# Returned expert rows: one plain transfer and one adding transfer into a buffer, then an add on VectorE, with new engine orders

### What is the reference?

```python
x = layernorm(x + attention(x))                 # 4 x 1024 tokens, width 256
shared = silu(x @ Ws_gate) * (x @ Ws_up) @ Ws_down
scores = softmax(x @ W_router)                  # 8 experts
topk_vals, topk_idx = top_k(scores, 2)
h = silu(x @ We_gate[e]) * (x @ We_up[e])       # for the two chosen experts e
routed = sum over the two of (h @ We_down[e]) * score
x = layernorm(x + routed + shared)
```

### What does the change do?

The first choice's rows of each tile come by a plain transfer on the SyncE queue into a buffer `yb`, laid over the routed weights, which are no longer read by then. The second choice's rows are added to this buffer by an adding transfer that GpSimd issues, and VectorE adds the buffer to `stream`. The engines' lists for tiles 4 to 7 are laid anew, the transposition of tile 4 stands one turn earlier in the routed loop, and the last tile is added, normalised and stored in two halves.

```diff
+        yb = [wr[:, j * TT * D:(j + 1) * TT * D].bitcast(F32).rearrange("p (b d) -> p b d", d=D) for j in range(TILES)]
+        UNITS = [(j, 0, TT) for j in range(TILES - 1)] + [(TILES - 1, 0, TT // 2), (TILES - 1, TT // 2, TT)]
+        y_pairs = y_rows[0:2 * TOKENS, :].rearrange("(b p c) d -> p b (c d)", p=P, c=2)
 # SyncE
+                for k in range(YBUF):
+                    sp.wait_ge(y_sent[k], 16 * len(range(k, MOST, YBUF)))
                 for j in range(TILES):
-                    sp.wait_ge(result_done, j + 1)
-                    sp.dma_start(flat[:, j * TT:(j + 1) * TT, :], result[j % 2]).then_inc(stored[j % 2], 16)
+                    sp.dma_start(yb[j], y_pairs[:, j * TT:(j + 1) * TT, 0:D]).then_inc(y_first[j], 16)
+                for u, (j, lo, hi) in enumerate(UNITS):
+                    sp.wait_ge(result_done, u + 1)
+                    sp.dma_start(flat[:, j * TT + lo:j * TT + hi, :], result[j % 2][:, lo:hi, :]).then_inc(stored[j % 2], 16)
 # TensorE, the routed loop (ScalarE's high and VectorE's low move likewise)
+                    if i == MOST - 1:
+                        front("T", EARLY)
                     if 1 <= i <= MOST:
                         hidden_turn(i - 1)
-                    if i == MOST:
-                        front("T", EARLY)
 # VectorE
-                    if t >= EARLY and t not in ADDED_FIRST:
-                        dve.wait_ge(y_second[t], 16)
                     dve.tensor_tensor(tokens(t), yP[:], tokens(t), ALU.add).then_inc(y_added, 1)
+                def add_last(half):
+                    t, lo, hi = UNITS[TILES - 1 + half]
+                    dve.wait_ge(down_full, t + 1 + half)
+                    dve.wait_ge(rows_added, TILES)
+                    dve.tensor_tensor(tokens(t)[:, lo:hi, :], yP[:, lo:hi, :], tokens(t)[:, lo:hi, :], ALU.add).then_inc(y_added, 1)
+                def add_rows(j):
+                    dve.wait_ge(y_second[j], 16)
+                    if j < TILES - 1:
+                        dve.wait_ge(y_added, j + 1)
+                    else:
+                        dve.wait_ge(sent, (LAST + 1) * rt.per["a_sent"])
+                    dve.tensor_tensor(tokens(j), yb[j], tokens(j), ALU.add).then_inc(rows_added, 1)
...
                 hidden_out(5, 0)
-                final_moments(0)
+                add_rows(0)
                 hidden_low(5, 0)
                 add_shared(4)
-                chunk(5, 1)
+                final_moments(0)
+                hidden_out(5, 1)
+                add_rows(1)
+                hidden_low(5, 1)
...
+                hidden_out(7, 2)
+                add_rows(7)
+                hidden_low(7, 2)
                 final_moments(6)
-                chunk(7, 2)
-                add_shared(7)
+                add_last(0)
                 final_moments(7)
+                add_last(1)
+                final_moments(8)
 # GpSimd
                 def add_second(j):
                     pool.wait_ge(y_first[j], 16)
-                    add_rows(j, 1, y_second)
+                    pool.dma_start(yb[j], y_pairs[:, j * TT:(j + 1) * TT, D:2 * D],
+                                   accum_op=ALU.add).then_inc(y_second[j], 16)
...
+                add_second(0)
+                add_second(1)
+                add_second(2)
                 rstd_of(0)
+                add_second(3)
+                rstd_of(1)
                 add_second(4)
+                add_second(5)
                 rstd_of(2)
                 add_second(6)
                 add_second(7)
+                for u in range(3, len(UNITS)):
+                    rstd_of(u)
```

More of the change, by code:

```diff
@@ L1368, in feed_forward @@
             sem(n) for n in ("fin_spread", "fin_pow", "fin_rstd", "result_done"))
-        ADDED_FIRST = (4, 5)
+        rows_added = sem("rows_added")
+        UNITS = [(j, 0, TT) for j in range(TILES - 1)] + [(TILES - 1, 0, TT // 2), (TILES - 1, TT // 2, TT)]
+        y_pairs = y_rows[0:2 * TOKENS, :].rearrange("(b p c) d -> p b (c d)", p=P, c=2)
         PIECES = ffn_pieces(*weights)
@@ L1432, in _ @@
                 flat = out.rearrange("b (t p) d -> p (b t) d", p=P)
+                for k in range(YBUF):
+                    sp.wait_ge(y_sent[k], 16 * len(range(k, MOST, YBUF)))
                 for j in range(TILES):
-                    sp.wait_ge(result_done, j + 1)
-                    sp.dma_start(flat[:, j * TT:(j + 1) * TT, :], result[j % 2]).then_inc(stored[j % 2], 16)
+                    sp.dma_start(yb[j], y_pairs[:, j * TT:(j + 1) * TT, 0:D]).then_inc(y_first[j], 16)
+                for u, (j, lo, hi) in enumerate(UNITS):
+                    sp.wait_ge(result_done, u + 1)
+                    sp.dma_start(flat[:, j * TT + lo:j * TT + hi, :], result[j % 2][:, lo:hi, :]).then_inc(stored[j % 2], 16)
                 for k in range(2):
-                    sp.wait_ge(stored[k], 16 * TILES // 2)
+                    sp.wait_ge(stored[k], 16 * sum(j % 2 == k for j, _, _ in UNITS))
             @block.tensor
@@ L1495, in project_down @@
                                      c == 0 and b % 2 == 0, c == SC - 1 and b % 2 == 1)
-                    if c == SC - 1:
-                        made.then_inc(down_full, 1)
+                        if c == SC - 1 and (b == TT - 1 or t == TILES - 1 and b == TT // 2 - 1):
+                            made.then_inc(down_full, 1)
                 def chunk(t, c):
@@ L1684, in _, with final_norm @@
                         row_high(i + 2)
-                def final_norm(j):
-                    act.wait_ge(fin_rstd, j + 1)
+                def final_norm(u):
+                    j, lo, hi = UNITS[u]
+                    act.wait_ge(fin_rstd, u + 1)
                     if j < 2:
@@ L1692, in final_norm @@
                         act.wait_ge(stored[j % 2], 16 * (j // 2))
-                    for b in range(TT):
+                    for b in range(lo, hi):
                         made = act.activation(result[j % 2][:, b, :], stream[:, j * TT + b, 0:D], ACT.Identity,
@@ L1702, in _ @@
                 chunk(5, 0)
-                final_norm(0)
                 chunk(5, 1)
@@ L1706, in _ @@
                 chunk(5, 2)
+                final_norm(0)
+                chunk(6, 0)
                 final_norm(1)
-                chunk(6, 0)
-                final_norm(2)
                 chunk(6, 1)
                 high("T", 7)
+                final_norm(2)
+                chunk(6, 2)
                 final_norm(3)
-                chunk(6, 2)
+                chunk(7, 0)
                 final_norm(4)
-                chunk(7, 0)
                 chunk(7, 1)
-                final_norm(5)
                 chunk(7, 2)
-                final_norm(6)
-                final_norm(7)
+                for u in range(5, len(UNITS)):
+                    final_norm(u)
             @block.vector
@@ L1863, in _, with final_moments @@
                         row_low(i + 2)
-                def final_moments(j):
-                    if j < EARLY or j in ADDED_FIRST:
-                        dve.wait_ge(y_second[j], 16)
-                    else:
-                        dve.wait_ge(y_added, j + 1)
-                    for b in range(TT):
+                def final_moments(u):
+                    j, lo, hi = UNITS[u]
+                    if j < TILES - 1:
+                        dve.wait_ge(rows_added, j + 1)
+                    else:
+                        dve.wait_ge(y_added, u + 1)
+                    for b in range(lo, hi):
                         made = dve.bn_stats(stats[:, b, :], stream[:, j * TT + b, 0:D])
                     link(made)
-                    for b in range(TT):
+                    for b in range(lo, hi):
                         made = dve.bn_aggr(moments[j % 2][:, b, :], stats[:, b, :])
@@ L1877, in final_moments @@
                         dve.wait_ge(fin_rstd, j - 1)
-                    dve.tensor_scalar(neg_mean[j % 2][:], moments[j % 2][:, :, 0], -1.0, 0.0, ALU.mult, ALU.add)
-                    dve.tensor_scalar(spread[j % 2][:], moments[j % 2][:, :, 1], rt.EPS, 0.0, ALU.add, ALU.add).then_inc(fin_spread, 1)
+                    dve.tensor_scalar(neg_mean[j % 2][:, lo:hi], moments[j % 2][:, lo:hi, 0], -1.0, 0.0, ALU.mult, ALU.add)
+                    dve.tensor_scalar(spread[j % 2][:, lo:hi], moments[j % 2][:, lo:hi, 1], rt.EPS, 0.0, ALU.add, ALU.add).then_inc(fin_spread, 1)
                 chunk(4, 0)
@@ L1885, in _ @@
                 hidden_out(5, 0)
-                final_moments(0)
+                add_rows(0)
                 hidden_low(5, 0)
                 add_shared(4)
-                chunk(5, 1)
+                final_moments(0)
+                hidden_out(5, 1)
+                add_rows(1)
+                hidden_low(5, 1)
                 low("T", 6)
+                hidden_out(5, 2)
                 final_moments(1)
-                chunk(5, 2)
+                hidden_low(5, 2)
+                add_rows(2)
+                hidden_out(6, 0)
```

(56 more changed lines are left out.)

### What does the profiler show before the change?

How to read it: one execution, slowest core, us unless ns; L and a number is a source line. 1 busy time by engine, 2 the same in 40 slices (tenths; PEclk the granted TensorE clock), 3 DMA queues, 4 the chain that set the end, 5 groups by cost and what they waited for, 6 DMA issues and landing times. The chain is left out here.

```text
span 2197.5 us, 46933 instructions
## 1 busy us (share of the span) xinstructions
PE 2138.6 (97%) x13589; PEld 1920.2 (87%) x13589; DVE 1606.4 (73%) x4579; ACT 1271.5 (58%) x2775; POOL 832.2 (38%) x1028
## 2 busy tenths in 40 slices
PE   8999999999999999999999999999999999889986
PEld 6899999988888899898898888888889998779985
DVE  5777777778777777777777777777787777665545
ACT  4555555655655556556555555656555565546644
POOL 5333333343333533343234533433335433054443
PEclk9999999999999999999999999999999999999998
DMA  3100100100000120100000201000001100234467
GB/s 114 49 19 19 38 20 15 39 20 21 20 20 16 35 65 20 34 20 16 19 21 20 74 20 39 21 21 20 16 20 45 35 5 1 79 105 123 122 126 158
DMA packets 99632, 93.02 MB, mean 42 GB/s; under 512 B 7657, under 2 KB 94969, under 8 KB 99289
## 3 DMA queue, kind: packets, MB, share of 16 engines
q1 hardware_dynamic: 84488, 64.28, 10.0%
q0 software_dynamic: 14928, 26.16, 4.7%
HBM read 66.34 MB, written 25.12 MB: 42 GB/s over the span
## 5 line engine op out<-in xcount | busy, mean ns | idle before, releaser
L1132 POOL TENSOR_SCALAR probs<-probs,inverse 128x128 f32<-128x128 f32 (+7 forms) x512 | 381.3, 747 | 768.5 <-DVE inverse L1050 767.9
L959 ACT ACTIVATE probs<-banks,shift 128x128 f32<-128x128 f32 (+7 forms) x512 | 379.3, 741 | 248.4 <-DVE shift L1044 244.5
L965 ACT ACTIVATE probsT_high<-turnP 128x512 fp32r<-128x512 f32 (+2 forms) x640 | 323.0, 532 | 182.9 <-PE turnP L886 178.2
L1054 DVE TENSOR_TENSOR probsT_low<-turnP,probsT_high 128x512 fp32r<-128x512 f32 (+2 forms) x640 | 375.0, 603 | 22.9 <-ACT probsT_high L965 20.2
L886 PE MATMUL turnP<-ident,probs 128*128 128x128 f32 x2304 | 339.5, 272 | 0.2 <-issue 0.2
L1041 DVE TENSOR_REDUCE row_max<-banks 128x1 f32<-128x128 f32 (+6 forms) x448 | 307.2, 686 | 0.2
L886 PEld LDWEIGHTS turnP<-ident,probs 128*128 128x128 f32 x2304 | 275.8, 140 | 30.5 <-issue 0.4
L803 PE MATMUL unitP<-probsT_high,v_low 128*128 128x512 f32 (+2 forms) x640 | 253.6, 396 | 4.0 <-DVE probsT_low L1054 3.2
L876 PE MATMUL banks<-kT_high,qT_high 128*128 128x512 f32 (+2 forms) x768 | 235.6, 361 | 7.6 <-issue 3.3
L803 PE MATMUL unitP<-probsT_high,v_high 128*128 128x512 f32 (+2 forms) x640 | 230.2, 360 | 0.0
L803 PE MATMUL unitP<-probsT_low,v_high 128*128 128x512 f32 (+2 forms) x640 | 230.1, 360 | 0.0
(11 more groups left out here) (275 smaller groups left out, 5174.9 us busy)
## 6 DMA issues: line engine op xcount, KB each, us to landing
x_stage<-x_disp SPq DMA_DIRECT2D x71, 129.0 KB
raw_wqk<-in_L_attn_w_q SPq DMA_DIRECT2D x64, 128.0 KB, 2.2
raw_wqk<-in_L_attn_w_k SPq DMA_DIRECT2D x64, 128.0 KB, 2.3
raw_wv<-in_L_attn_w_v SPq DMA_DIRECT2D x32, 256.0 KB, 2.7
raw_wo<-in_L_attn_w_o SPq DMA_DIRECT2D x32, 256.0 KB, 2.7
stream<-y_rows POOLq DMA_DIRECT2D x16, 512.0 KB, 6.9
x_stage<-in_L_attn_query SPq DMA_DIRECT2D x8, 512.0 KB, 4.5
stream<-in_L_attn_query SPq DMA_DIRECT2D x4, 1024.0 KB, 6.0
```

The lines of the kernel that those rows point to most:

```text
L959: act.activation(probs[quad][:, i, 0:keys], slot[:, at0:at0 + keys], ACT.Exp, bias=shift[:, row:row + 1], scale=SCALE, accum_out=row_sum[: ...
L965: act.activation(high, source, ACT.Copy).then_inc(turn_high, 1)
L1054: dve.tensor_tensor(low, source, high.bitcast(F32), ALU.subtract).then_inc(turn_low_done, 1)
L1132: pool.tensor_scalar(r, r, inverse[:, row:row + 1], 1.0, ALU.mult, ALU.mult).then_inc(divided, 1)
```

### How long did it take before?

| what | value |
|---|---|
| time, median of 3 | 2203.15 us (2200.56 to 2203.41) |
| profiled execution, its time | 2199.28 us |
| profiled execution, its span | 2197.5 us |
| TensorE busy in the span | 97% |
| VectorE busy in the span | 73% |
| TensorE busy from 2107 to 2198 us | 67.5 of 91 us |
| VectorE busy from 2107 to 2198 us | 44.75 of 91 us |
| granted TensorE clock 2120 to 2137, 2137 to 2154, 2172 to 2186 us | 1.00, 0.80, 0.88 |
| DMA engines' share 2120 to 2137, 2137 to 2154, 2172 to 2186 us | 1.09, 1.02, 0.87 |
| last VectorE instruction ends | about 2190.6 us |

### What happened to the run time?

Change in run time: -0.41%.

The changed kernel takes 2193.4 us (median of six runs, 2191.64 to 2196.79) against 2202.81 us before in the same comparison: 9.4 us less, ratio 0.9959 with a 95% interval of 0.995 to 0.9969. The profiled execution after has a span of 2192.8 us; before it was 2197.5 us.

A forecast was written before the change was run, and what follows sets the result against it. VectorE, not TensorE, was to set the pace, with last moments at 2179 us against 2190.6; with some waits between engines the span ends near 2187 instead of 2197.5, 11 us less: 2192 us, range 2185 to 2199.

The forecast's parts named there:

- TensorE's stops were the loss: After the routed loop, TensorE waits 4.0 us for VectorE and 5.4 us for ScalarE; with lower clock, about 13 us.
- Cheaper transfers, 13 us of transfer time: Eight of sixteen adding transfers become plain ones on the SyncE queue, worth about 8 x 1.6 = 13 us.
- the root: Claim that row transfers cause TensorE's two stops; GpSimd itself waited 19.7 us for such transfers.
- VectorE's eight adds cost 9.8 us and set the pace: Eight more 1.22 us adds bring VectorE's work from the first rows on to about 42 of 56 us, pacing instead of TensorE.
- the danger I had named for the stores: Rival: plain reads crowd out adding ones or stores queue behind them, add_rows stalls VectorE and TensorE; about 2209 us; slower: 0.05.
- the last low part at 2173 us: VectorE's hidden_low of the last chunk was forecast at about 2173 us.
- the last moments at 2179 us: VectorE's last moments were forecast at 2179 us, against 2190.6 before.
- Tile 4 transposed a turn earlier, 1.7 us of gain: Front T4 one turn earlier in the routed loop fills a hole of 1.7 us before the first chunk.
- the hole it fills: The 1.7 us hole before the first chunk, which the earlier front T4 was to fill.
- The halved last tile, about 3 us: Halving the last tile saves about 3 us of the tail, partly counted already in the last moments' forecast time.
- The time, 11 us less: Span to end near 2187 instead of 2197.5 us, time 2192 us; faster by over 0.2%: 0.87.

### Why the time fell, and where the prediction was right and wrong

**The main cause** is the new order of VectorE's and ScalarE's work in the last four tiles; the plain transfers are a second condition, which pays only under that order. With the new transfers and VectorE's adds, but the old orders, the later transposition and an undivided last tile, the kernel took 2201.44 us, not told apart from 2202.8 us before; the stretch from VectorE's last product of the routed loop to the end took 85.9 us against 86.3 us before and 76.5 us after. TensorE stood idle for 23.6 us of that stretch, against 23.0 us before and 15.4 us after. The two orders belong together: with VectorE's old order alone put back the stretch takes 83.9 us (time 2202.05 us), with ScalarE's old order alone 94.7 us (2212.53 us). Under the new orders the plain transfers count: with both rows of each tile brought by adding transfers the stretch takes 82.1 us (2197.35 us), 5.6 us more than with plain ones.

The order works in two ways. First, the adds and moments stand between a hidden product and its low part, where VectorE had waited 0.70 us for ScalarE each time: 7.7 us of such waits before the change, 2.1 us after. Second, ScalarE's normalisations stand later, behind the moments: ScalarE's waits for GpSimd's offset fell from 19.5 us before to 12.9 us with the new transfers under the old orders and to 4.7 us with the new orders. TensorE's waits for a silu fell too, from 5.4 to 1.0 us, but they were already at 1.7 us under the old orders. The waits before (total us, times, longest), and the two kinds of the first sort after:

```profile
ACT x_stage L1694 <- POOL offset L1953: 19.5, 6, 6.7
...
DVE hid_low L1775 <- ACT hid_high L1621: 5.6, 8, 0.7
...
DVE xT_low L1775 <- ACT xT_high L1621: 2.1, 3, 0.7
```

```profile
DVE hid_low L1782 <- ACT hid_high L1628: 1.4, 2, 0.7
...
DVE xT_low L1782 <- ACT xT_high L1628: 0.7, 1, 0.7
```

The sum closes only in part. The new transfers under the old orders give 0.4 us of the 9.8; the halves add 1.3 us and the earlier transposition of tile 4 takes 2.5 us, each measured against the final kernel. About 10.6 us are then left for the two lists, an estimate that takes the parts as additive. The lists do not add up by themselves: VectorE's new list under ScalarE's old one made the stretch longer, and under ScalarE's new one 7.5 us shorter.

Point by point:

- **TensorE's stops were the loss: right in kind, not in size.** I named two waits, for a tile behind late rows and for a silu behind a normalisation, and put their cost with the lower clock after them at 13 us. Both shrank, from 9.4 to 3.4 us together, and the granted clock was 1.00 from 2126 to 2175 us, where it had been 0.80 between 2137 and 2154 us. In the whole stretch TensorE is idle 7.6 us less and busy 2.2 us less, which makes up the 9.8 us. But no run shows the 13 us, more than the whole gain, and with the new transfers under the old orders the silu's stop was mostly gone while TensorE stood elsewhere as long as before.
- **Cheaper transfers, 13 us of transfer time: right as busy time, wrong as the root.** Both queues together fell from 71 to 59 us. Under the old orders the new transfers brought 0.4 us. Under the new orders, with both rows brought by adding transfers again, the stretch grew by 5.6 us and the time was 2197.35 us, so 4.2 of the 9.8 us stay without the plain transfers. Of the 5.6 us, 3.7 lie in one wait, VectorE's for the first tile's rows: 5.3 us against 1.6 us. The Trainium skill, page "DMA: Bandwidth & Descriptors", section "SWDGE vs HWDGE vs iDMA", puts plain transfers on SyncE or ScalarE and adding ones on GpSimd. The changed kernel does this, and its trace has 5.4 us of busy time per MB on the GpSimd queue (33.3% of 93 us for 5.77 MB, the last scatters among them) and 3.2 us on the SyncE queue (30.5% for 8.91 MB).
- **VectorE's eight adds cost 9.8 us and set the pace: mis-sized.** Cut to four columns of each row, they gave back 2.4 us (74.1 us, time 2190.22 us) of 8.4 us. Of the other 6 us, 3.1 lie in gaps in which VectorE would wait for ScalarE's high part anyway. VectorE carries the chain that ended last from 2140 to 2158 us and again from 2175 to 2188 us; in between a silu behind a normalisation that waits for a 9.45 us store joins in, which is a small form of the danger I had named for the stores. I had put the last low part at 2173 us and the last moments at 2179 us; they came at 2181.2 and 2187.7 us. The routed loop ended 5.1 us later in this profile than in the one before, so 3 to 4 us of the delay are a miss.
- **Tile 4 transposed a turn earlier, 1.7 us of gain: wrong in sign, as far as two traces show.** With it put back the kernel took 2190.26 us against 2193.4 us, and the stretch 73.9 us against 76.5 us. The early turn puts the transposition and its parts ahead of the last routed rows, whose scatter then starts 1.8 us later, and the first returned rows with it. TensorE's wait of 1.7 us before the first chunk is gone, but a wait of 1.5 us for the last routed block's low part has come in its place. I counted the hole it fills on TensorE and not whom it delays.
- **The halved last tile, about 3 us: mis-sized.** It is 1.3 us: with the last tile whole the stretch took 77.8 us. The moments of tile 6 now stand ahead of the first half's add.
- **The time, 11 us less: 9.4 measured.** The direction and most of the size came out, but not by the forecast terms: the adds were priced 6 us too high (2.4 us back for 8.4 us cut), the transposition and the halves together 5.9 us too favourably, and the order, which I read mainly as a result of the faster transfers, is the cause itself. That such errors nearly cancelled is luck.

### What carries over to other kernels?

Price added work on an engine by the waits it can stand in, not by its busy time: taking 8.4 us out of eight adds of 1.22 us saved only 2.4 us here, in part because VectorE had gaps of 0.70 us beside them. When one engine's list is moved, move the lists of the engines that wait for it as well; with VectorE's new list and ScalarE's old one the stretch was 18 us longer than with both new, and longer than before the change. And before filling a hole on one engine by pulling work forward, see which transfer chain starts behind the work that is pushed back.

### What did the runs show of the hardware?

Some of GpSimd's small operations became longer beside VectorE's adds of two SBUF operands. In the kernel after, GpSimd's power on 128x4 took up to 2.54 us and its product up to 1.14 us; with the adds cut to four columns the maxima were 1.40 and 0.20 us. In the kernel before, which has no such adds, they were 2.05 and 0.49 us, so the adds are not all that lengthens them. GpSimd's timeline of the kernel after (start, us, line, operation, idle before):

```profile
2151.67 2.54 POOL L1981 TENSOR_TENSOR rstd<-spread,a_minus_half 128x4 f32<-128x4 f32 x1 [3.32 <-DVE spread L1899]
...
2158.28 1.14 POOL L1983 TENSOR_TENSOR offset<-neg_mean,rstd 128x4 f32<-128x4 f32 x1
```

VectorE's adds ran from 2152.09 to 2153.31 us and from 2158.15 to 2159.36 us, inside or across these two. The Trainium skill, page "SBUF — State Buffer", section "SBUF: two separate sides", says that VectorE and GpSimd share one pair of ports as an exclusive lock, which a VectorE operation with two SBUF inputs takes against a GpSimd operation that reads SBUF. The trace agrees with GpSimd being held: 2.54 us less 1.40 us is 1.14 us, about the length of one 1.22 us add; that the lock is the reason is argued from this, not shown. What this costs of the whole time was not measured by itself.
